# Sizes of two, four and five blocks, paired block tests and carried counts in a mixture-of-experts kernel

## The diff under test

- `SIZES = (2, 4, 5)`: the plan rounds each expert's block count up to 2, 4 or 5, with three small VectorE operations in place of four before the scan. `for_each_size` has three copies of the code and three tests in place of five.
- `for_blocks` stands in for `per_block`: blocks 0 and 1 run without a test, 2 and 3 share one, 4 has one of its own.
- The count and the sum for an expert are no longer loaded anew by TensorE, ScalarE and VectorE: the second expert of an iteration takes over the registers of the first (`snap` holds the sum). Two loads stand at the top of an iteration and one in each expert, where three stood in each expert. GpSimd and SyncE load as before.
- The turning of the first expert's rows is written out with the same pairs.

```diff
+SIZES = (2, 4, 5)
         def for_each_size(eng, n, work):
-            for k in range(1, NB + 1):
+            for k in SIZES:
                 with eng.If(n == k):
                     work(k)
...
-        def per_block(eng, n, b, work):
-            if b == 0:
-                work(0)
-            else:
-                with eng.If(n > b):
-                    work(b)
+        def for_blocks(eng, n, work):
+            for less, more in zip((0,) + SIZES, SIZES):
+                if less == 0:
+                    for b in range(more):
+                        work(b)
+                else:
+                    with eng.If(n > less):
+                        for b in range(less, more):
+                            work(b)
...
-                    for b in range(NB):
-                        per_block(pool, n, b, scatter)
+                    for_blocks(pool, n, scatter)
...
             first_rows(0)
             first_upper(0)
-            for j in (1, 3):
-                with act.If(n0 > j):
-                    first_rows(j)
-            for j in range(1, NB):
-                with act.If(n0 > j):
-                    first_upper(j)
-                    if j == 2:
-                        with act.If(n0 == NB):
-                            first_rows(NB - 1)
+            first_rows(1)
+            with act.If(n0 > 2):
+                first_rows(3)
+            first_upper(1)
+            with act.If(n0 > 2):
+                first_upper(2)
+            with act.If(n0 > 4):
+                first_rows(4)
+            with act.If(n0 > 2):
+                first_upper(3)
+            with act.If(n0 > 4):
+                first_upper(4)
...
             with act.Fori(0, NE // 2) as it:
+                n_next, first_next = blocks_of(act, it * 2), blocks_before(act, it * 2)
                 for odd in range(2):
                     e = it * 2 + odd
-                    n, first = blocks_of(act, e), blocks_before(act, e)
-                    n_next, first_next = blocks_of(act, e, 1), first + n
+                    n, first = n_next, first_next
+                    n_next, first_next = blocks_of(act, e, 1), act.snap(first + n)
...
-            small(dve.tensor_scalar(nb, counts, float(P), 1.0, ALU.is_gt, ALU.add))
-            for j in range(2, NB):
-                small(dve.scalar_tensor_tensor(nb, counts, float(P * j), nb, ALU.is_gt, ALU.add))
+            small(dve.tensor_scalar(nb, counts, float(P * SIZES[0]), float(SIZES[1] - SIZES[0]), ALU.is_gt, ALU.mult))
+            small(dve.scalar_tensor_tensor(nb, counts, float(P * SIZES[1]), nb, ALU.is_gt, ALU.add))
+            small(dve.tensor_scalar(nb, nb, float(SIZES[0]), None, ALU.add))
...
-                            for b in range(NB):
-                                per_block(dve, n, b, result)
+                            for_blocks(dve, n, result)
...
-                        for b in range(NB):
-                            per_block(pe, n, b, down)
+                        for_blocks(pe, n, down)
```

More of the change, by code:

```diff
@@ L1481, in first_lower @@
                                   hBT[0][0][:, :, j * P:(j + 1) * P].bitcast(F32), ALU.subtract).then_inc(hBT_ready, 1)
[L1483 to L1489, removed]
+            first_lower(0)
+            with dve.If(n0 > 2):
+                dve.wait_ge(xr_loaded[0], 16)
+                dve.tensor_scalar(first_hB[2], xr[0][:, 2, 0:D], xr[0][:, 2, C_RSTD:C_RSTD + 1],
+                                  xr[0][:, 2, C_NMR:C_NMR + 1], ALU.mult, ALU.add).then_inc(row_turned, 1)
+            first_lower(1)
+            with dve.If(n0 > 2):
+                first_lower(2)
+                first_lower(3)
+            with dve.If(n0 > 4):
+                first_lower(4)
             def first_units(k):
@@ L1495, in _ @@
             with dve.Fori(0, NE // 2) as it:
+                n_next, first_next = blocks_of(dve, it * 2), blocks_before(dve, it * 2)
                 for odd in range(2):
                     e = it * 2 + odd
-                    n, first = blocks_of(dve, e), blocks_before(dve, e)
-                    n_next, first_next = blocks_of(dve, e, 1), first + n
+                    n, first = n_next, first_next
+                    n_next, first_next = blocks_of(dve, e, 1), dve.snap(first + n)
                     for fq in range(FQ):
@@ L1864, in first_turn @@
                 last.then_inc(hBT_full, 1)
-            for j in range(NB):
-                per_block(pe, n0, j, first_turn)
+            for_blocks(pe, n0, first_turn)
             pe.wait_ge(w1_ready, 1)
@@ L1875, in _ @@
             with pe.Fori(0, NE // 2) as it:
+                n_next, first_next = blocks_of(pe, it * 2), blocks_before(pe, it * 2)
                 for odd in range(2):
                     e = it * 2 + odd
-                    n, first = blocks_of(pe, e), blocks_before(pe, e)
-                    n_next, first_next = blocks_of(pe, e, 1), first + n
+                    n, first = n_next, first_next
+                    n_next, first_next = blocks_of(pe, e, 1), pe.snap(first + n)
                     for fq in range(FQ):
```

## The computation

```python
x = x + tanh(g_xattn) * xattn(layernorm(x), ctx)            # first half, not touched
h = layernorm(x)
idx = argmax(softmax(h @ gate_w.T + gate_b)); top = max(softmax(...))
pos = rank of the token among those of its expert; keep = pos < 640   # capacity
buf[idx, pos] = h                                           # (8, 640, 512)
eout = relu(buf @ w1[e] + b1[e]) @ w2[e] + b2[e]            # w1 512x2048, w2 2048x512
x = x + tanh(g_ffn) * eout[idx, pos] * top * keep
```

## Where the time went without the edit

| | us |
|---|---|
| median of 3 runs | 1247.69 |
| lowest, highest | 1238.03, 1249.26 |
| profiled execution, its own time | 1253.28 |
| its span in the profile | 1251.6 |
| PE busy, whole span | 1119.7 (89%) |
| DVE, ACT, POOL busy | 670.2, 518.2, 471.7 |
| second half, in the trace (first matmul of its kind to the end) | 532 to 1251.6 |

### Its profile

The page is one execution under the profiler, slowest core; times in us unless marked ns, Lnnn a source line. Parts: engine busy times, 40 slices in busy tenths (PEclk is TensorE's granted clock), DMA queues, the critical chain, the costliest instruction groups (busy, mean ns, idle before and its releaser), DMA issues.

```text
span 1251.6 us, 21212 instructions
## 1 busy us (share of the span) xinstructions
PE 1119.7 (89%) x6864; PEld 1014.4 (81%) x6865; DVE 670.2 (54%) x1189; ACT 518.2 (41%) x794; POOL 471.7 (38%) x429
## 2 busy tenths in 40 slices
PE   5889999999999998399988899988899999977785
PEld 5678999999999996378777799877799889966674
DVE  5667777787877777323454433454523532253462
ACT  2455566665556654323334233244333223224331
POOL 3145666666666664311233212332221221132152
PEclk9989999999999999599988899999899999988898
DMA  8901122221112112333254311353422252234330
GB/s 320 380 16 52 68 85 85 77 91 68 63 68 83 65 59 91 106 111 101 83 207 138 131 69 69 106 194 137 138 85 86 78 183 69 69 121 139 112 126 16
DMA packets 66652, 136.03 MB, mean 109 GB/s; under 512 B 4165, under 2 KB 4433, under 8 KB 66445
## 3 DMA queue, kind: packets, MB, share of 16 engines
q1 hardware_dynamic: 60677, 120.03, 27.7%
q0 software_dynamic: 4720, 12.83, 2.7%
q10 hardware_dynamic: 1048, 0.45, 0.1%
HBM read 101.51 MB, written 34.49 MB: 109 GB/s over the span
## 4 chain that ended last, share of the span: by engine, by line
PE 82%; issue 7%; DVE 5%; ACT 3%; DMA 2%; POOL 1%; SPq 0%; DVEq 0%; ACTq 0%; POOLq 0%
PE sc L1604 12%; PE sc L1605 12%; PE sc L1606 12%; PE acc L1604 11%; PE acc L1606 11%; PE acc L1605 11%; PE tp L1626 3%; PE sc L1646 1%; DVE xr L1519 1%; PE tp L1661 1%; DMA raw_w<-in_L_xattn_Wkv_w_dram 1%; PE tp L1699 1%; PE tp L1838 1%; ACT ctxTh L903 1%; PE tp L1605 1%
## 5 line engine op out<-in xcount | busy, mean ns | idle before, releaser
L1034 ACT ACTIVATE hid<-sc,b1T 128x320 f32<-128x320 f32 (+2 forms) x176 | 91.8, 523 | 411.9 <-PE sc L1606 352.6
L776 POOL TENSOR_TENSOR W20l<-raw_w,W20h 128x2048 fp32r<-128x2048 f32 x16 | 76.7, 4793 | 263.8 <-ACT W20h L855 263.8
L776 POOL TENSOR_TENSOR W21l<-raw_w,W21h 128x2048 fp32r<-128x2048 f32 x16 | 77.5, 4844 | 247.1 <-ACT W21h L855 247.1
L1469 DVE CAST hidT1h<-hid 128x256 fp32r<-128x256 f32 (+2 forms) x64 | 35.4, 553 | 207.2 <-ACT hid L1034 204.4
L1469 DVE CAST hidT0h<-hid 128x256 fp32r<-128x256 f32 (+2 forms) x64 | 28.7, 448 | 115.0 <-ACT hid L1034 112.9
L646 POOL TENSOR_TENSOR s<-s,mx 128x1232 f32<-128x1232 f32 x32 | 72.3, 2262 | 40.5 <-DVE mx L1250 40.4
L1604 PE MATMUL sc<-hBT0l,W11h 128*128 128x320 f32 (+2 forms) x192 | 65.7, 342 | 21.5 <-issue 21.5
L655 POOL TENSOR_TENSOR s<-s,rden 128x1232 f32<-128x1232 f32 x32 | 72.0, 2252 | 28.7 <-DVE rden L1299 28.7
L1604 PE MATMUL acc<-xnTl,WqTh 128*128 128x256 f32 x256 | 74.8, 292 | 3.3 <-DVE xnTl L1307 3.3
L1604 PE MATMUL sc<-hBT0l,W10h 128*128 128x320 f32 (+2 forms) x192 | 65.1, 339 | 12.6 <-issue 11.9
L1606 PE MATMUL acc<-xnTh,WqTh 128*128 128x256 f32 x256 | 72.4, 283 | 0.0
(11 more groups left out here) (279 smaller groups left out, 3713.5 us busy)
## 6 DMA issues: line engine op xcount, KB each, us to landing
raw_w<-in_L_ffn_w_dram SPq DMA_DIRECT2D x64, 1024.0 KB, 5.1
dispatched_rows<-row SPq DMA_DIRECT2D x1, 10320.0 KB, 40.7
xr<-dispatched_rows SPq DMA_DIRECT2D x7, 1290.0 KB, 8.3
x_in<-in_x_dram SPq DMA_DIRECT2D x16, 512.0 KB, 4.9
row<-in_x_dram SPq DMA_DIRECT2D x16, 512.0 KB, 3.7
out_dram<-row SPq DMA_DIRECT2D x16, 512.0 KB, 2.8
raw_w<-in_L_xattn_Wkv_w_dram SPq DMA_DIRECT2D x2, 1024.0 KB, 13.1
b2b<-in_L_ffn_b_dram SPq DMA_DIRECT2D x8, 256.0 KB, 4.3
```

What stands on the lines that cost most here:

```text
L776: pool.tensor_tensor(W2[i][1][:, :, :], raw2[i][:, :, :], W2[i][0][:, :, :].bitcast(F32), ALU.subtract).then_inc(w2_ready, 1)
L1034: act.activation(dst, up_out(j, k, h), ACT.Relu, bias=b1T[:, bass.ds(col + j, 1)]).then_inc(hid_made, 2 // parts_of(k))
L1469: dve.tensor_copy(hi, hid_of(j, k)).then_inc(hid_hi, 1)
```

## On the chip

New time over old: 0.9604, so faster.

The kernel takes 1199.1 us (median of 4 runs, 1195.75 to 1200.74) against 1245.99 us (1238.03 to 1249.26) of the kernel before beside it: ratio 0.9604, 95% interval 0.9573 to 0.9635, so 4.0% less (the two medians alone give 0.9624, inside the interval). The forecast was 1231 us, with 1215 at the low end.

A forecast was written before the change was run, and what follows sets the result against it. The prediction took TensorE as the bound in the second half, waiting most on issue. It put 16 us on shorter gaps and perhaps 2 on clock and loads, took 17 off: 1247.7 - 17 = 1231 us, between 1215 and 1245.

The forecast's parts named there:

- no arithmetic is added: Whole kernel: rounding adds no work, as no expert has one or three blocks; matmuls, transposes, splits and transfers stay.
- which waits would shrink, and where: TensorE's issue waits, 53.6 us in 21 gaps, stand almost only in the four experts of two blocks and would shrink.
- the size of the shrinking: Experts of two blocks: 11 jumps a quarter become 6; gaps shrink by about a third, 0.3 x 53.6 = 16 us.
- the clock: After long gaps: fewer stretches at a dropped clock, with loads saved at the boundaries of experts, may give 2 us more.
- The prediction's own sign of it: After 6.60 us of issue, matmuls went at 0.43 us apart before they got fast again.
- the way to the other side: Fetching code after jumps causes gaps; new placement adds some in five-block experts, about 1256 us; slower by over 1%: 0.05.

## Looking back

### Why the forecast missed: the waits were found, their cause and size were not

**The main cause.** TensorE's code for experts of one and three blocks, which no expert of this input uses, was brought in by DMA all the same, and its presence there alone cost 36 to 38 of the 47 us, most of it as waits of TensorE in the experts of two blocks. With these copies dropped on all engines and nothing else of the change but the rounded plan, the kernel takes 1200.5 us against 1248.9 before; with them put back into the changed kernel (1199.1 us) on TensorE alone, 1237.4; with the two copies put back there behind one test, 1236.8; and with five tests but bodies of one instruction for the unused sizes, 1200.8. The 16 KB packets on the queue of TensorE's instructions, in the same order, were 97 (125 before), 125, 125 and 97.

**Right: no arithmetic is added.** The prediction read from the three widths of ScalarE's take-outs that every expert has two, four or five blocks. Matmuls stayed 6864 and take-outs 176.

**Right in the main: which waits would shrink, and where.** It named TensorE's issue waits, "almost only" in the experts of two blocks. These waits fell from 57.6 to 15.4 us, and 43.7 of the 52.9 us between the profiled spans lie in the four experts of two blocks. Two gaps of 5.03 us stood in experts of five blocks all the same, each after the loop's jump back, though the prediction said that these had none; they went to 4.01 and 4.05 us.

**Wrong: the size of the shrinking, because it was taken for the cost of jumps.** This is the step that failed. The prediction counted 11 jumps in a quarter of such an expert, 6 after, and took 0.3 of the 53.6 us of issue waits that it summed, 16 us. The waits of that sum fell by 53.6 - 15.4 = 38.2 us, over twice that, and all issue waits, with 4.0 us that the sum had left out, by 42.2. (Its two terms, 16 and 2 us, make 18, and it took 17; that changes little.) Counting jumps was the wrong measure: with five tests for each group of units and nearly empty bodies the kernel took 1200.8 us, as against 1199.1 with three. What counts is the code between them. Queue q8 brings TensorE's code: its packets went from 97 to 125 with the copies put back on TensorE alone, while the other instruction queue stayed at 69. Here are its packets, MB and share of the 16 DMA engines' time in the kernel before, first for an expert of two blocks (797.8 to 865.9 us), then for one of five (980.9 to 1095.5 us):

```profile
q8 instruction: 11, 0.18, 1.1%
```

```profile
q8 instruction: 11, 0.18, 0.6%
```

and in the kernel after, for the same two experts (782.2 to 841.5 and 953.6 to 1066.7 us):

```profile
q8 instruction: 8, 0.13, 1.0%
```

```profile
q8 instruction: 8, 0.13, 0.5%
```

This expert of two blocks has as many packets as the one of five, 11, so the copies that it skips are brought in too, but it lasts 68.1 us and not 114.6. After, it is 8. (Where a stretch has the loop's jump back in it, 14 or 15 were counted before and 10 to 12 after; the last expert, with the program's end, had 15 and 11.) The packets themselves fill 1.1% of the DMA engines' time, so it isn't their bandwidth. That TensorE gets to a place before its code has come is how this document reads it: no row of the profile names the wait, but the waits go with the packets in every run, and a q8 packet starts in each of the seven gaps of over 4 us of the kernel before. At the turn from an expert of two blocks to the next the chain before has ScalarE's take-out as the last producer, and then nothing but issue:

```profile
861.56 0.48 ACT hid L1034
862.04 3.88 issue
865.92 0.63 PE sc L1604
```

The last matmul before it started at 861.14 us, and TensorE was idle for 4.50 us. The only q8 packet between 861.4 and 865.9 us starts at 862.6 and takes about 1 us. At the same turn after, the matmul starts as soon as ScalarE is done:

```profile
840.97 0.48 ACT hid L1037
841.50 0.41 PE sc L1615
```

The Trainium skill, "Runtime: NRT & Kernel Launch", in "Instruction fetch mechanics", says that the sequencer fetches code in blocks of 16 KiB by a DMA queue of its own, strictly one after the other, and that a taken branch to a place outside of what it holds stalls until that place is fetched. The trace agrees as far as it goes: 16 KB packets (2.05 MB in 125), 11 of them in an expert of two blocks and in one of five, and 42 us of issue waits that go when less code is jumped over.

**Wrong: the clock.** The prediction gave the lower clock of the stretches behind long gaps, and the saved loads together, 2 us. With 6864 matmuls in both, TensorE's busy time fell by 16.1 us. It fell most where the clock rose most: in the seventh expert from 61.41 us at a granted clock of 0.88 to 57.04 at 0.95, while in the sixth, at 1.00 in both, it moved by 0.25. So a long gap is paid twice, as idle time and in the matmuls at the lower level (1.2 GHz) that follow it: behind the 4.50 us gap the granted clock was 0.50 from 866 to 869 us. Short gaps did not do this: from 817 to 852 us, with issue gaps of 0.33 to 1.80 us, the granted clock stayed at 1.00. The prediction's own sign of it, matmuls 0.43 us apart near 1130 us, stood behind a second wait of 2.73 us and not directly behind the 6.60 us of issue that it named. The terms agree: idle time 36.8 us and busy time 16.1 us make the 52.9 us between the spans.

**The parts that mattered little.** Tests for pairs of blocks alone made 1242.7 us of 1248.9 (interval of the ratio 0.994 to 0.9983), counts taken over alone 1246.3 (0.9964 to 0.9999). On top of the three copies they brought nothing measurable: the ratio to the kernel before was 0.9618 without and 0.9604 with them. The turns of the loop, where loads were saved too, keep most of their waits: the gaps at the start of an iteration, where the code also jumps back, went from 5.03, 5.03 and 7.22 us to 4.01, 4.05 and 6.33 us. What they wait for was not taken apart.

**Right, and misread: the way to the other side.** The prediction's slower case was that the gaps come from fetching code after a jump. That agrees with every run; but there is less code to fetch after the change, so it made the kernel faster still. Read as the main case, it would have asked how much code goes, not how many jumps.

**Still open.** With the copies back on TensorE alone the kernel is still faster than the kernel before, by 0.8% (the medians are 11.5 us apart). Pairs and counts, measured each alone, come to about 6 + 3 us by their medians; the shorter code of ScalarE and VectorE was not run by itself. As dropping the copies on all engines brought 48 us and putting them back on TensorE took away 38, some 10 us may be theirs. Also open is why the gap at 862 us lasts over 2 us beyond the end of its packet; no run takes it apart. Between 861 and 866 us the transfers of weights filled 74% of the DMA engines, and whether they delay the code was not tested.

### What to carry to other kernels

In code that picks one of several unrolled copies at run time, the copies that aren't picked cost time too: here 28 packets of 16 KB of TensorE code that never ran cost 36 us, while the tests before them cost nothing beyond the interval of some 5 us. So count the packets of the instruction queues by stretches, apart from those with a loop's jump back: where a short stretch of work asks for as many as a long one and shows "issue" gaps, cut unrolled copies that the data don't need, before tests or register loads are thinned out. A long gap can also lower the clock of what comes after it, as the one of 4.50 us did here and those of up to 1.80 us did not, so it is worth more than its own length.

### What was not expected of the hardware

- TensorE's instruction packets do not depend on what is skipped: 11 in an expert of two blocks and 11 in one of five, with no jump back in either. A stretch with the loop's jump back had 14 or 15 there, and 10 to 12 against 8 in the kernel after, so the jump back brings 2 to 4 more. From 530 us on there were 104 in each kernel with all five copies on TensorE and 76 in each with three.
- Skipped TensorE code is dear, 36 us for 28 packets, or 1.3 us for each (1236.8 - 1200.8 = 36.0), and four more small tests in each quarter of an expert cost nothing beyond the interval (the ratio to the kernel before is 0.9604 with them and without them). Here 36 us holds the idle time and the slower matmuls behind it.
